# SyncE issues the experts' loads behind the second unit's maxima rows, and GpSimd's pieces on them move behind image 1's parts

### What does this kernel compute?

```python
h = tok(x, W)                                   # 17-row patches, DFT, linear: (B, 1024, 64)
h = h + attn0(layernorm(h))                     # causal, 8 heads of 8
h = h + ffn0(layernorm(h))                      # 16 experts, top 2: relu(x @ w1[e] + b1[e]) @ w2[e] + b2[e]
h = h + attn1(layernorm(h))                     # 4 heads of 16
h = h + ffn1(layernorm(h))                      # slice attention
# attention: softmax(q @ k.T * scale [+ causal mask]) @ v, then a projection
```

### Which lines change?

Two of the five lists change. In SyncE's, `m0.loads` moves from behind `a0.rows.0` to behind `a0.rows.1`. In GpSimd's, `m0.b2`, `m0.tables` and `m0.weights.0-2` move from ahead of image 1's `a1.root`, `a1.parts` and `a1.stack` to behind them. No instruction is added or removed.

```diff
 SYNC_ORDER = """
 t0.load t0.x.0-1 t0.ones t1.x.0 a0.loads.0 t1.x.1 a0.loads.1 a0.loads.3 a0.loads.2 a0.stack.1 a0.fill a0.fetch.1
-a0.rows.0 m0.loads a0.rows.1-2 a1.stack.0 a1.fetch.0 c0.loads a0.rows.3 a1.stack.1 a1.fetch.1 a1.rows.0-3 c0.stack.0
+a0.rows.0-1 m0.loads a0.rows.2 a1.stack.0 a1.fetch.0 c0.loads a0.rows.3 a1.stack.1 a1.fetch.1 a1.rows.0-3 c0.stack.0
...
 GPSIMD_ORDER = """
-a0.consts a0.root.0-1 a0.parts.1.0-2 a0.stack.1 a0.bias a1.bias m0.b2.0-4 m0.tables m0.weights.0-2 a1.root.0-1
-a1.parts.0.0-2 a1.stack.0 a1.parts.1.0-2 a1.stack.1 m0.beta m0.weights.3 m0.root.0-1 m1.root.0 m1.beta m1.root.1
+a0.consts a0.root.0-1 a0.parts.1.0-2 a0.stack.1 a0.bias a1.bias a1.root.0-1 a1.parts.0.0-2 a1.stack.0 a1.parts.1.0-2
+a1.stack.1 m0.b2.0-4 m0.tables m0.weights.0-2 m0.beta m0.weights.3 m0.root.0-1 m1.root.0 m1.beta m1.root.1
```

### What does the profiler show before the change?

One profiled execution on the slowest core, in us unless ns is written; L12 is line 12 of the kernel. 1 busy time (PEld: TensorE's weight loads), 2 busy tenths in 40 slices (PEclk: granted clock), 3 DMA queues, 4 the chain that ended last, 5 costly groups with the idle time before them and its releaser, 6 DMA issues.

```text
span 456.7 us, 7578 instructions; the slowest of 8 cores (451.5 to 456.7 us)
## 1 busy us (share of the span) xinstructions
PE 427.1 (94%) x2784; PEld 180.2 (39%) x2784; DVE 316.8 (69%) x690; ACT 251.6 (55%) x531; POOL 92.3 (20%) x101
## 2 busy tenths in 40 slices
PE   8998969999999999999999999998999999979995
PEld 4663335454455443332222222222325422235643
DVE  4359959898998732646364899489899952779831
ACT  1251426846768887455455201686663799745621
POOL 9250341610003000010053000053000010444400
PEclk9999989999999999999999999999999999989999
DMA  7815550355000000000004600035500000000011
GB/s 228 274 28 122 117 183 3 100 114 104 3 3 3 1 3 2 0 1 0 0 1 100 178 4 1 1 92 127 143 14 3 1 1 1 1 0 1 2 24 23
DMA packets 18486, 22.96 MB, mean 50 GB/s; under 512 B 7219, under 2 KB 15195, under 8 KB 18194
## 3 DMA queue, kind: packets, MB, share of 16 engines
q1 hardware_dynamic: 18018, 21.31, 18.4%
q0 software_dynamic: 432, 1.18, 0.9%
HBM read 16.30 MB, written 6.13 MB: 49 GB/s over the span
## 4 chain that ended last, share of the span: by engine, by line
PE 67%; DVE 12%; DMA 9%; ACT 5%; SPq 3%; issue 2%; POOL 1%; ACTq 0%; DVEq 0%; POOLq 0%
PE banks L632 10%; PE banks L651 9%; PE banks L603 9%; DVE attn_mxp L751 8%; PE banks L1042 7%; PE banks L1048 7%; DMA attn_ks<-attn_stack 4%; PE banks L221 2%; ACT attn_probs L534 2%; PE banks L1361 2%; DMA attn_stack<-attn_parts 2%; PE banks L1482 2%; PE banks L1347 2%; PE banks L1031 2%; PE banks L1463 2%
## 5 line engine op out<-in xcount | busy, mean ns | idle before, releaser
L751 DVE TENSOR_REDUCE attn_mxp<-banks 128x1 f32<-128x512 f32 (+3 forms) x320 | 174.0, 601 | 24.4 <-PE banks L603 12.1
L534 ACT ACTIVATE attn_probs<-banks 128x512 f32<-128x512 f32 (+3 forms) x320 | 149.6, 536 | 56.5 <-PE banks L632 25.0
L603 PE MATMUL banks<-attn_ks,attn_qs 99*128 99x512 bf16 (+4 forms) x320 | 99.0, 353 | 6.3 <-DMA attn_ks<-attn_stack 2.7
L651 PE MATMUL banks<-attn_qs,attn_ks 99*128 99x512 bf16 (+4 forms) x320 | 92.4, 351 | 5.5 <-DMA attn_qs<-attn_mrows 4.1
L632 PE MATMUL banks<-attn_probs,attn_v 128*32 128x512 f32 (+3 forms) x640 | 72.1, 538 | 0.3 <-ACT attn_probs L534 0.2
L975 ACT ACTIVATE moe_hs<-banks 128x512 f32<-128x512 f32 x64 | 35.3, 594 | 49.0 <-PE banks L1042 46.8
L603 PEld LDWEIGHTS banks<-attn_ks,attn_qs 128*128 128x128 bf16 (+1 forms) x320 | 29.5, 98 | 69.7 <-DVE attn_mxp L751 52.0
L651 PEld LDWEIGHTS banks<-attn_qs,attn_ks 128*128 128x128 bf16 (+1 forms) x320 | 29.7, 98 | 55.7 <-ACT attn_probs L534 35.3
L1139 DVE TENSOR_TENSOR moe_xg<-norm_xt,banks 128x512 f32<-128x512 f32 x32 | 21.9, 684 | 36.0 <-PE banks L1031 34.4
L75 POOL TENSOR_TENSOR norm_stat<-norm_stat,norm_mhalf 128x4 f32<-128x4 f32 x16 | 16.4, 1030 | 127.6 <-DVE norm_stat L63 127.6
L1042 PE MATMUL banks<-moe_xg,moe_w 64*128 64x512 f32 x128 | 36.1, 639 | 1.2 <-ACT moe_hs L975 1.2
(11 more groups left out here) (192 smaller groups left out, 502.2 us busy)
## 6 DMA issues: line engine op xcount, KB each, us to landing
tok_x<-tok_x_dram SPq DMA_DIRECT2D x4, 576.0 KB, 10.9
attn_stack<-attn_parts SPq DMA_DIRECT2D x11, 192.0 KB, 3.0
tok_x<-tok_x_dram SPq DMA_DIRECT2D x4, 512.0 KB, 12.0
moe_w<-moe_w_dram SPq DMA_DIRECT2D x2, 1024.0 KB, 8.7
attn_qs<-attn_stack SPq DMA_DIRECT2D x4, 396.0 KB
attn_ks<-attn_stack SPq DMA_DIRECT2D x4, 396.0 KB
attn_stack<-attn_parts SPq DMA_DIRECT2D x11, 128.0 KB, 2.8
attn_qs<-attn_stack SPq DMA_DIRECT2D x6, 192.0 KB, 4.2
```

The source lines that it names most:

```text
L534: act_e.activation(probs[:, GH * slot + j, 0:w], scores_t[:, n % SCORES, 0:w], ACT.Exp, scale=SCALE).then_inc(exp_done, 1)
L603: r = pe.matmul(out[:, 0:w], qs[b][0:K, qt // QT, hh // PACK, P * (qt % QT):P * (qt % QT) + P], ks[b][0:K, kh, hh, 0:w], start=True, stop= ...
L651: r = pe.matmul(into, ks[b][0:K, kt // 4, h0 + j, P * (kt % 4):P * (kt % 4) + P], qs[b][0:K, qh, (h0 + j) // PACK, q0 - 512 * qh:512], sta ...
L751: dve.tensor_reduce(mxp[:, k % 4, j, qt % QT, kh:kh + 1], banks[:, plan.bank[n], 0:w], AX.X, ALU.max)\
```

### How fast was the old version?

| | |
|---|---|
| time, median of 3 runs | 459.15 us (458.36 to 459.25) |
| profiled execution: its own time | 458.49 us |
| profiled execution: span of the slowest core (core 1) | 456.7 us |
| spans of the eight cores | 451.5 to 456.7 us |
| PE busy | 427.1 us, 94% |
| DVE busy | 316.8 us, 69% |
| ACT busy | 251.6 us, 55% |
| POOL busy | 92.3 us, 20% |

### What was expected?

The prediction took TensorE's in-order list to bound the kernel where the change acts. Terms: 5.7 - 3.7 - 1.3 = 0.7 us, plus 0.8 us, sum 1.5 us gained; forecast 457.6 us, range 454.6 to 460.6.

### Faster or slower?

The kernel now needs 0.59% less time.

With the change the kernel takes 455.96 us (median of 6 runs, 454.96 to 456.34), against 458.75 us for the kernel before in 6 runs. The ratio is 0.9941, 95% interval 0.9918 to 0.9963: 2.7 us less, between 1.7 and 3.8.

A forecast was written before the change was run, and what follows sets the result against it.

The forecast's parts named there:

- The wait for unit 1's rows goes, with the low clock: At unit 1's first score: TensorE's 4.1 us wait goes, and most likely 1.6 us of low-clock loss: 5.7 us gained.
- A new wait at unit 2's rows: At unit 2's score, rows issued into the experts' traffic: TensorE waits some 3.7 us, low clock probably 1 to 1.6 us.
- slack on both sides: GpSimd's moved pieces have room before and after, as their first reader comes with the experts' gate; no cost in the sum.
- Image 1's parts start earlier and so does their fetch: Image 1's parts start 5.7 us earlier and its fetch no longer holds TensorE: 0.8 us gained.

### Why the gain was 2.7 us where 1.5 was forecast

The main cause: SyncE now sends unit 1's maxima rows, two DMAs of 6 KB, ahead of the experts' 3 MB and not behind them, so that TensorE no longer idles 3.6 to 4.4 us near 61 to 65 us, and no longer runs at half clock for 3.4 us (6.8 on two cores) behind it. That is worth 5.5 us by 74 us of the trace. GpSimd's reordering is the condition that lets it stand: with SyncE's move alone the kernel took 463.2 us against 458.7, because image 1's norm then queued behind weights that had not landed, and TensorE waited 6.4 to 9.2 us for it.

Point by point:

- The wait for unit 1's rows goes, with the low clock: forecast 4.1 + 1.6 = 5.7 us, measured 5.5. The wait was 3.8 us in the median of the cores. With ten dummy matmuls put into the wait of the kernel before, some cores kept the clock and some lost it; from the wait's end to the place at 74 us it was 7.7 us on cores that kept it and 9.0 on those that lost it, so the clock's share is 1.3 of the remaining 1.7.
- A new wait at unit 2's rows: the forecast had the place right and the size wrong, and this is the term that missed most. It had the traffic end at 76.5 us, a wait of 3.7 and a low clock of 1.3, 5.0 us given back. Measured were 1.8 us in the median: the unit's first score ran between 73.1 and 76.6 us, after a wait of 0.7 to 0.9 us on four cores and 2.1 to 2.9 on four, and the clock fell on three only. Two lengths were taken over from the trace of before and did not hold. From the first small load to the first weight SyncE took 3.3 us, not 4.6, as one small load's issue that had taken 1.71 us now took 0.43. This is no chance of one core: it was 4.3 to 5.0 us on all eight cores before, and 3.3 on all eight of the changed kernel and of every kernel here with the loads behind unit 1's or unit 2's rows; why is open. And from the first weight's issue to the score that had waited for the rows it was 12.9 to 13.9 us on all cores before; now it was 13.2 to 13.9 on four cores and 11.8 to 12.0 on the other four.
- The forecast gave GpSimd's moved pieces "slack on both sides" and so no cost: wrong, worth 1.0 us. Their reader is indeed far off, but they now run beside a step of VectorE that is critical: a 0.17 us subtraction took 1.19 us on all eight cores, ending with the last of GpSimd's three. With GpSimd's move alone the kernel took 460.8 us against 458.7; with the three pieces moved on from 92 to 138 us and later it took 454.1, and the subtraction 0.17 again. The subtraction reads two SBUF operands and GpSimd's piece reads SBUF too. The Trainium skill, "SBUF — State Buffer", "Who interferes with whom", says that a VectorE instruction with two SBUF inputs contends with a GpSimd instruction that reads SBUF, and that the port pair they share is an exclusive lock; the trace agrees, with 1.02 us added to a 0.17 us step beside a piece of 1.26 us. With GpSimd's move alone a cast, with one SBUF operand, was held in the same way on two cores (1.16 and 1.09 us for 0.16).
- Image 1's parts start earlier and so does their fetch: forecast 0.8 us, measured 0.3, at 96 us.

Together: 5.5 - 1.8 + 0.3 - 1.0 = 3.0, and 0.2 us are lost by 115 us, where and why is open. That the gain came out only 1.2 us above the forecast is in part luck: what is given back at unit 2's rows was put 3.2 us too high, and the other terms together 1.9 us too favourably. The lead of 2.8 us then holds to 309 us without a change; in the profiled executions it is 1.8 us at the end, as from 400 us on stretches of low clock fell on five cores after and three before, one of them 13.7 us long. What brings these about is not shown.

A third place for the loads was tried too. With them issued behind unit 2's rows as well, no core waited for those rows, and all were 5.5 us ahead at 81 us; but image 1's stores now went out behind the loads, the keys came late, TensorE waited 6 to 8 us, and the kernel took 462.3 us against 457.9. In all three places it is what SyncE issues behind the loads that comes late: the waits for the rows ended from 1.3 us before to 0.4 us behind the landing of the last load, before and after the change. The Trainium skill, "DMA: Bandwidth & Descriptors", "Queues, rings and completion order", says that on each DMA engine the descriptors of a queue are consumed in ring order; all of these go by SyncE's queue, and the trace agrees. No run sent the rows by another queue during the loads, so it is not shown that the common queue, and not the load on the DMA engines as such, holds them back. Why the rows land some 2 us later on four cores than on the other four stays open too.

### What carries over to other kernels?

In these runs small transfers that SyncE issued behind a bulk load landed at about the time when the load did, so the load's place has to be picked by what is issued in the ten or so us behind it: here each of three neighbouring places makes another small transfer the victim, and the best and the worst differ by about 7 us against the kernel before. A piece that waits for such a load may have to move with it in the other in-order lists, or the wait comes back by another engine, as it did here with GpSimd. And a piece with a distant reader still needs a place where the other engine of its pair, VectorE for GpSimd, has nothing short and critical to do.

### What did the runs show of the hardware?

- Two DMAs of 6 KB behind 3 MB on SyncE's queue ended TensorE's wait some 7 us after the second was issued (58.1 to 65.1 us before the change).
- GpSimd's 128x512 f32 subtraction (1.26 us) held a VectorE subtraction of 16 columns for 1.02 us, on every core of the changed kernel; reductions of VectorE from PSUM that ran beside the same pieces kept their times (0.41 us for 256 columns).
- Stretches of half clock came in lengths of 3.4, 6.8, 10.2 and 13.7 us; one of 3.4 us cost 1.3 us of time, in a part where VectorE catches up behind it (busy 5.55 of the next 5.6 us on core 1 before). The same wait can end with or without one: idle times of 2.38 us (core 0) kept the clock, and of 2.14 and 2.24 us (cores 3 and 6) lost it.
